# First cross attention: softmax by score bank, and the scaling by the inverse sums on ScalarE

### What does this kernel compute?

```python
xn = _layernorm(x, gamma_media, beta_media)          # context, (4, 1024, 256)
ln = _layernorm(latents, gamma_lat, beta_lat)        # latents, (4, 64, 256)
q = ln @ Wq + bq
kv_input = jnp.concatenate([xn, ln], axis=1)         # 1088 rows
kv = kv_input @ Wkv + bkv
k, v = jnp.split(kv, 2, axis=-1)
q, k, v = (to_heads(q), to_heads(k), to_heads(v))
q = q * DH ** (-0.5)
sim = jnp.einsum('bhid,bhjd->bhij', q, k)
attn = jax.nn.softmax(sim, axis=-1)
out = jnp.einsum('bhij,bhjd->bhid', attn, v)
out = out.transpose(0, 2, 1, 3).reshape(b, -1, INNER)
return out @ Wo + bo
```

### Which lines change?

Softmax parts by bank.

The maximum of a tile becomes three reductions, one per bank, and the first of them waits only for bank 0 (a new semaphore). The exponential becomes three instructions, one per bank, each with its own sum and its own signal; TensorE's scores of the next tile wait for each bank by itself. VectorE adds three sums instead of two and takes the reciprocal; the multiplication of the 1088 probabilities by it moves from VectorE to a ScalarE copy with a scale, which stands right behind the exponential in ScalarE's order. The load of the bias rows counts on another load's semaphore. The waits for inverse sums in a later attention that uses the same semaphore count from 16 on. The diff without the list of semaphores:

```diff
@@ -185,11 +185,11 @@
         rstd = sb("rstd", [P, KT])
         tiny = sb("tiny", [P, 64])
         nmax = sb("nmax", [P, TILES_D])
-        mx = sb("mx", [P, TILES_D])
-        mx2 = mx[:, :].rearrange("p (k a) -> p k a", a=2)
+        mx = sb("mx", [P, TILES_A, 3])
         pair_ones = sb("pair_ones", [P, 2 * DH1])
         sums = sb("sums", [P, TILES_D, 2])
         rinv = sb("rinv", [P, TILES_D])
+        sums_a = sums[:, :, :].rearrange("p k a -> p (k a)")[:, 0:3 * TILES_A].rearrange("p (k a) -> p k a", a=3)
         rowv = sb("rowv", [P, 4, 32])
         bq_scaled = tiny[:, 48:48 + H0]
         qb = sb("qb", [P, TILES_A])
@@ -401,7 +401,7 @@
             load_ctx(0)
             sp.dma_start(wkt0, wkt0_in.rearrange("(h p) n -> p h n", p=P)).then_inc(sem["wkt0"], 16)
             load_ctx(1)
-            sp.dma_start(rows[:, :], rows_in.partition_broadcast(P).rearrange("p a n -> p (a n)")).then_inc(sem["rows"], 16)
+            sp.dma_start(rows[:, :], rows_in.partition_broadcast(P).rearrange("p a n -> p (a n)")).then_inc(sem["wqkv"], 16)
             sp.dma_start(wqkv[:, :, :], wqkv_in.rearrange("(o p) n -> p o n", p=P)).then_inc(sem["wqkv"], 16)
             sp.dma_start(wproj[:, :, :], wproj_in.rearrange("(o p) n -> p o n", p=P)).then_inc(sem["wqkv"], 16)
             load_ctx(2)
@@ -737,10 +737,13 @@
                 if k >= 2:
 
                     act.wait_ge(sem["pt_psum"], 3 * (k - 1))
-                act.activation(prob[:, k % 2, 0:S].rearrange("p (j n) -> p j n", j=2), scores[:, 0:2, :], ACT.Exp,
-                               bias=nmax[:, k:k + 1], accum_out=sums[:, k, 0:1])
-                act.activation(prob[:, k % 2, S:S0], scores[:, 2, 0:N], ACT.Exp,
-                               bias=nmax[:, k:k + 1], accum_out=sums[:, k, 1:2]).then_inc(sem["exp_done"], 1)
+                for j, part in enumerate((slice(0, 512), slice(512, S), slice(S, S0))):
+                    act.activation(prob[:, k % 2, part], scores[:, j, 0:part.stop - part.start], ACT.Exp,
+                                   bias=nmax[:, k:k + 1], accum_out=sums_a[:, k, j:j + 1]).then_inc(sem["exp_done"], 1)
+
+            def scale_a(k):
+                act.wait_ge(sem["rinv_ready"], k + 1)
+                act.activation(prob[:, k % 2, :], prob[:, k % 2, :], ACT.Copy, scale=rinv[:, k:k + 1]).then_inc(sem["p_ready"], 1)
 
             def ot_evac(t, lo=0, hi=H0):
                 for h in range(lo, hi):
@@ -773,6 +776,8 @@
                     exp_a(k)
                 if k == 0:
                     lat_evac()
+                if k < TILES_A:
+                    scale_a(k)
                 if k == 4:
                     softplus()
                 if k in (12, 13):
@@ -1124,12 +1129,14 @@
                 v.tensor_copy(qb[:, lo:hi], bk(4 if lo == 0 else 3)[:, lo:hi])
 
             def max_a(k):
+                v.wait_ge(sem["s_first"], k + 1)
+                v.tensor_reduce(mx[:, k, 0:1], scores[:, 0, :], X, ALU.max)
                 v.wait_ge(sem["s_ready"], k + 1)
-                v.tensor_reduce(mx2[:, k, 0:1], scores[:, 0:2, :], XY, ALU.max)
-                link(v.tensor_reduce(mx2[:, k, 1:2], scores[:, 2, 0:N], X, ALU.max))
+                v.tensor_reduce(mx[:, k, 1:2], scores[:, 1, :], X, ALU.max)
+                link(v.tensor_reduce(mx[:, k, 2:3], scores[:, 2, 0:N], X, ALU.max))
                 if k == 0:
                     qb_evac(0, 4)
-                link(v.tensor_reduce(nmax[:, k:k + 1], mx2[:, k, :], X, ALU.max, negate=True))
+                link(v.tensor_reduce(nmax[:, k:k + 1], mx[:, k, :], X, ALU.max, negate=True))
 
                 v.tensor_scalar(nmax[:, k:k + 1], nmax[:, k:k + 1], qb[:, k:k + 1], qb[:, k:k + 1], ALU.subtract, ALU.add)\
                     .then_inc(sem["nmax"], 1)
@@ -1163,10 +1170,9 @@
 
             def norm_a(k):
 
-                v.wait_ge(sem["exp_done"], k + 1)
-                link(v.tensor_tensor(rinv[:, k:k + 1], sums[:, k, 0:1], sums[:, k, 1:2], ALU.add))
-                link(v.reciprocal(rinv[:, k:k + 1], rinv[:, k:k + 1]))
-                v.tensor_scalar(prob[:, k % 2, :], prob[:, k % 2, :], rinv[:, k:k + 1], None, ALU.mult).then_inc(sem["p_ready"], 1)
+                v.wait_ge(sem["exp_done"], 3 * (k + 1))
+                link(v.tensor_reduce(rinv[:, k:k + 1], sums_a[:, k, :], X, ALU.add))
+                v.reciprocal(rinv[:, k:k + 1], rinv[:, k:k + 1]).then_inc(sem["rinv_ready"], 1)
 
             def row_to_x(name):
 
@@ -1182,7 +1188,7 @@
 
                 if lo == 0:
 
-                    v.wait_ge(sem["wqkv"], 32)
+                    v.wait_ge(sem["wqkv"], 48)
                 for o in range(lo, hi):
                     ins = v.tensor_reduce(wscale[:, o:o + 1], wqkv[:, o, :] if o < 6 else wproj[:, o - 6, :], X, ALU.max,
                                           apply_absolute_value=True)
@@ -1277,7 +1283,6 @@
                     last[k]()
                 if k == TILES_A:
 
-                    v.wait_ge(sem["rows"], 16)
                     row_to_x("bo0")
             v.wait_ge(sem["vector_step"], steps[0])
             for t in range(T):
@@ -1809,8 +1814,6 @@
                 if k == 0:
 
                     pe.wait_ge(sem["q_done"], H0 + G + 2)
-                if k >= 1:
-                    pe.wait_ge(sem["exp_done"], k)
                 pe.wait_ge(sem["queries_lo"], k + 1)
 
                 passes = ((0, cols_hi[:, b % 2, :, :]), (0, cols_lo[:, lo_place[b], :, :]), (1, cols_hi[:, b % 2, :, :]))
@@ -1818,9 +1821,15 @@
                     if r == 0:
 
                         pe.wait_ge(sem["cols_lo"], 4 * b + 2 * (j + 1))
+                    if k >= 1:
+                        pe.wait_ge(sem["exp_done"], 3 * (k - 1) + 1 + j)
                     for n, (a, c) in enumerate((a, c) for a in range(3) for c in range(KC)):
                         part, columns = passes[a]
-                        mm(bk(j), qs[k % 2][:, part, c, :], columns[:, c, j * 512:(j + 1) * 512], start=n == 0, stop=n == 3 * KC - 1)
+                        ins = mm(bk(j), qs[k % 2][:, part, c, :], columns[:, c, j * 512:(j + 1) * 512], start=n == 0, stop=n == 3 * KC - 1)
+                    if j == 0:
+                        ins.then_inc(sem["s_first"], 1)
+                if k >= 1:
+                    pe.wait_ge(sem["exp_done"], 3 * k)
                 if r == 0:
 
                     pe.wait_ge(sem["latcols"], b + 1)
@@ -2213,7 +2222,7 @@
                 ins.then_inc(sem["sd_used"], 1)
                 if part == 3:
 
-                    pe.wait_ge(sem["rinv_ready"], n + 1)
+                    pe.wait_ge(sem["rinv_ready"], TILES_A + n + 1)
                     pe.transpose(bk(6 + n % 2)[:, P:2 * P], rinv_rep[:, n % 2, :], ident[:, :]).then_inc(sem["rinv_psum"], 1)
 
 
```

More of the change, by code:

```diff
@@ L83 @@
 SMALL = ("attn", "next", "wo1", "wq", "wk", "wv", "wo")
-LOADS = ("x", "cols", "rows", "wq0", "wkt0", "wvo0", "wqkv", "tables")
+LOADS = ("x", "cols", "wq0", "wkt0", "wvo0", "wqkv", "tables")
 EVENTS = LOADS + (
@@ L88 @@
     "lat_psum", "lat_done", "q_psum", "q_done", "f_psum", "ctx_normed", "prep_psum",
-    "prep_done", "latcols", "s_ready", "nmax", "exp_done", "p_ready", "pt_psum", "pt_done", "pv_done", "u_done",
+    "prep_done", "latcols", "s_first", "s_ready", "nmax", "exp_done", "p_ready", "pt_psum", "pt_done", "pv_done", "u_done",
     "wv_psum", "ot_done", "y0_psum", "x_done", "w_int", "small_psum", "small_done", "aux_in", "queries_hi", "queries_lo",
```

### What did one profiled run look like?

The page is one execution under the profiler, slowest core; times in us unless marked ns, Lnnn a source line. Parts: engine busy times, 40 slices in busy tenths (PEclk is TensorE's granted clock), DMA queues, the critical chain, the costliest instruction groups (busy, mean ns, idle before and its releaser), DMA issues.

```text
span 480.3 us, 8637 instructions
## 1 busy us (share of the span) xinstructions
PE 428.2 (89%) x3380; PEld 329.7 (69%) x3380; DVE 341.2 (71%) x848; ACT 206.3 (43%) x405; POOL 94.0 (20%) x120
## 2 busy tenths in 40 slices
PE   5999899999999999747689877999997987999984
PEld 2887788888888889323343535766775564899984
DVE  3884899978867641789851267899984768868772
ACT  1542753515622201157211056878870350557650
POOL 6145058681000000000000047416001000000000
PEclk8988999999999999896889997999999889999998
DMA  7991200000000200899072299542245000059600
GB/s 253 354 241 50 87 2 1 1 0 1 1 1 1 81 8 0 315 373 360 4 262 89 54 250 374 113 128 51 90 161 193 0 2 1 0 179 313 212 0 25
DMA packets 38602, 55.61 MB, mean 116 GB/s; under 512 B 1408, under 2 KB 31632, under 8 KB 38560
## 3 DMA queue, kind: packets, MB, share of 16 engines
q1 hardware_dynamic: 38560, 55.04, 36.5%
HBM read 54.77 MB, written 0.26 MB: 115 GB/s over the span
## 4 chain that ended last, share of the span: by engine, by line
PE 69%; DVE 16%; issue 8%; ACT 2%; DMA 2%; POOL 1%; SPq 0%; POOLq 0%; DVEq 0%
PE bank L1860 12%; PE scores L1823 10%; PE scores L2365 6%; PE scores L2194 3%; PE bank L2211 3%; PE scores L2179 3%; PE bank L2383 3%; PE bank L2194 3%; PE scores L1842 3%; PE scores L2383 2%; PE scores L1715 2%; DMA sb_ctx<-in_ctx 2%; DVE sb_wA L1503 2%; PE scores L2105 2%; PE bank L1876 2%
## 5 line engine op out<-in xcount | busy, mean ns | idle before, releaser
L1503 DVE CUSTOM_DVE_ANT_0 sb_wA<-scores,sb_maskb 128x1024 f32<-128x1024 f32 x32 | 38.9, 1217 | 5.0 <-PE scores L2179 5.0
L1823 PE MATMUL scores<-sb_cols_hi,sb_qs 128*128 128x512 f32 x128 | 40.8, 421 | 1.2 <-ACT sb_prob L742 0.9
L740 ACT ACTIVATE sb_prob<-scores,sb_nmax 128x1024 f32<-128x1024 f32 x16 | 17.8, 1112 | 54.8 <-DVE sb_nmax L1134 54.7
L1715 PE MATMUL scores<-sb_identb 128*128 128x512 bf16 x119 | 33.3, 443 | 7.7 <-DVE sb_arena_o L1391 5.8
L892 ACT ACTIVATE sb_wA<-sb_wA,sb_nmax 128x1024 f32<-128x1024 f32 x32 | 36.8, 1151 | 5.3 <-DVE sb_nmax L1503 4.3
L583 POOL TENSOR_TENSOR sb_rstd<-sb_var,sb_half 128x2 f32<-128x2 f32 (+1 forms) x5 | 3.9, 774 | 173.3 <-DVE sb_var L1027 123.7
L1128 DVE TENSOR_REDUCE sb_mx<-scores 128x1 f32<-128x1024 f32 x16 | 19.6, 1223 | 17.0 <-PE scores L1828 17.0
L1715 PEld LDWEIGHTS scores<-sb_identb 128*128 128x128 bf16 x119 | 13.0, 111 | 25.0 <-issue 13.8
L1823 PEld LDWEIGHTS scores<-sb_cols_hi,sb_qs 128*128 128x128 f32 x128 | 24.0, 197 | 7.2 <-ACT sb_prob L742 1.2
L1860 PE MATMUL bank<-sb_pt,sb_ctx 128*128 128x256 f32 x128 | 29.0, 379 | 0.0
L1860 PEld LDWEIGHTS bank<-sb_pt,sb_ctx 128*128 128x128 f32 x128 | 23.7, 190 | 2.9
(11 more groups left out here) (518 smaller groups left out, 1147.0 us busy)
## 6 DMA issues: line engine op xcount, KB each, us to landing
sb_ctx<-in_ctx SPq DMA_DIRECT2D x6, 1024.0 KB, 8.5
sb_xnt<-in_ctxt SPq DMA_DIRECT2D x32, 128.0 KB, 6.2
sb_ring<-in_w1b SPq DMA_DIRECT2D x4, 1024.0 KB, 8.6
sb_ring<-in_w2b SPq DMA_DIRECT2D x4, 1024.0 KB, 11.7
sb_wA<-in_w1b SPq DMA_DIRECT2D x4, 1024.0 KB, 5.0
sb_wA<-in_w2b SPq DMA_DIRECT2D x4, 1024.0 KB, 7.6
sb_ring<-in_w2a SPq DMA_DIRECT2D x3, 1024.0 KB, 7.6
sb_ring<-in_w1a SPq DMA_DIRECT2D x2, 1024.0 KB, 7.4
```

The source lines that it names most:

```text
L1503: v.tensor_tensor_reduce(smd[:, k % SCORE_BUFFERS, :], pair, maskb[:, :], -1.0 / 16.0, -MASKED * 100.0, ALU.add, ALU.min, nmax[:, k:k + 1] ...
L1715: mm(bank, identb[:, :], identb[:, :].unsqueeze(1).broadcast_to([P, 4, P]), start=True, stop=True)
L1823: mm(bk(j), qs[k % 2][:, part, c, :], columns[:, c, j * 512:(j + 1) * 512], start=n == 0, stop=n == 3 * KC - 1)
```

### What were the times without the change?

| what | value |
|---|---|
| median of three runs | 477.32 us (476.68 to 478.75) |
| profiled execution: its time | 481.97 us |
| profiled execution: span of the profile | 480.3 us |
| TensorE busy, share of the span | 428.2 us, 89% |
| VectorE busy | 341.2 us, 71% |
| ScalarE busy | 206.3 us, 43% |
| maximum over banks 0 and 1 (L1128), 16 times | mean 1223 ns |
| exponential over banks 0 and 1 (L740), 16 times, accumulator reads listed apart | 17.8 us |
| copies of the transposed parts (L1145), 32 times | mean 681 ns |

### What happened to the run time?

New time over old: 1.0074, so slower.

| | before | changed |
|---|---|---|
| median of 11 runs | 477.42 us (475.19 to 480.72) | 481.77 us (479.20 to 485.23) |
| ratio to before | | 1.0074, 95% interval 1.0046 to 1.0101 |
| profiled execution, span | 480.3 us | 481.5 us |
| VectorE busy | 341.2 us | 328.4 us |
| ScalarE busy | 206.3 us | 229.2 us |

The two profiled spans stand closer than the medians, as the profiled execution of before (481.97 us) was a slow one for its kernel, in part through TensorE's granted clock: it was 0.50 from 34 to 40 us there and 1.00 in the same stretch of the changed kernel. That half clock cost the execution of before about 2.8 us (twelve score products 5.49 us against 3.03 us one tile earlier, the last four 0.73 against 0.40).

The account below looks back on a forecast made before the run. TensorE was taken to bound the kernel where the change acts. A gain of 1.3 us at the start less 0.3 us lost at three changes of batch entry left 1.0 us: 476.3 us, range 474.3 to 478.6.

Parts of the forecast that it names:

- TensorE bounds this stage and gains only at the start, 1.3 us: While the pipeline fills, TensorE's waits shrink by 1.3 us; elsewhere it is busy throughout, so a shorter softmax chain gains nothing.
- The wait of the scores for the last exponential: At the start, TensorE's 0.9 us in two places before overwriting score banks; predicted to vanish with banks handed back singly.
- The further 0.4 us: At the start, the shorter wait for VectorE's copies of transposed parts, behind the maximum; predicted to vanish.
- The price of the scaling on ScalarE: Per tile, ScalarE gets an estimated 1.2 us plus a short wait for inverse sums; VectorE loses 0.79 us.
- The slack of the last piece: Before bank 1 of the next tile, the last column piece's 0.9 us of slack just used up; 0.3 us lost in all.
- The delay: On ScalarE, scaling ahead of the last column piece's copy makes that piece about 1.8 us later, before VectorE's earlier start.
- The relief: VectorE, freed of the scaling, starts the step of the last column piece 0.6 to 0.9 us earlier.
- The way to slower: Without VectorE's earlier start, three batch-entry changes stall 0.9 us each, 2.7 against 1.3 gained: 478.7 us; slower had chance 0.12.

### Why was the prediction wrong?

**The main cause.** The kernel became slower because the scaling of the probabilities by their inverse sums was put on ScalarE ahead of the copies of the next context pieces. Moved behind those copies, with every instruction kept, it gave 477.57 us instead of 481.77, a ratio to before of 0.9982 (0.9941 to 1.0023); alone, without the softmax by bank, it gave 482.40 us (1.0093, 1.0051 to 1.0135). The traces bear the difference out: from the first score product of tile 2 to the end of the stage the changed kernel took 154.56 us and the one with the scaling behind the pieces 148.72 (39.62 to 194.18 us, 39.85 to 188.57), as long as the kernel before with its 148.65. Of these 5.8 us, 4.4 to 4.5 lie around tile 4 (2.53 us of waiting, 1.9 us lost at half clock after it), 1.0 at the change to the third batch entry and 0.3 at that to the fourth.

**TensorE bounds this stage and gains only at the start, 1.3 us: about right.** The wait of the scores for the last exponential, 0.9 us, vanished. The further 0.4 us, a wait for a copy of a transposed part, did not: 0.35 us of it stand in the changed kernel too. From the first score product of tile 0 to that of tile 2 the changed kernel took 12.77 us and the kernel before 16.64, of which about 2.8 are the half clock of that one execution: 1.1 us gained, by estimate. The softmax by bank with the scaling left on VectorE took 475.47 us, a ratio of 0.9938 (0.9890 to 0.9987), so that half of the change is a gain, between 0.6 and 5.3 us by the interval; the waits of TensorE account for about 1 us of it, and the rest is not explained.

**The price of the scaling on ScalarE: right.** The estimate was 1.2 us a tile; the traces show 1.20 us, against 0.79 us on VectorE. The page "ScalarE: Activation LUTs" of the Trainium skill gives, under "What ACT_TABLE_LOAD costs", about 280 ns and 0.833 ns an element for an instruction with one operand per partition, 1.19 us by estimate for 1088 elements; the trace agrees.

**The slack of the last piece, "just used up", 0.3 us lost in all: the step that failed.** A batch entry takes four steps, one for each of its tiles; in the third and fourth, four pieces of context columns are made for the next entry, and before the change the low part of the last one was ready 0.9 us before TensorE wanted it. The prediction set 1.8 us of delay in the fourth step of a batch entry, by the scaling ahead of that piece on ScalarE, against these 0.9 us of slack and 0.6 to 0.9 us by which a relieved VectorE would begin that step earlier. The delay was sized well: from the start of tile 3's maximum to the finished low part it took 5.4 us before (56.34 to 61.77) and 7.4 us after (53.73 to 61.09), 1.9 more. The relief came out with the wrong sign. Counted from the end of the scores of tile 3, the maximum began 0.9 us later in the kernel before (55.47, 56.34) and 2.5 us later in the changed one (51.20, 53.73). By the prediction's own sum, 1.9 us of delay and 1.7 us of later start (2.53 less 0.87) less 0.9 us of slack make 2.7 us, against 2.53 us of waiting measured. The same displacement happens one step earlier, and it was overlooked there: in the third step too ScalarE scales before it copies a piece. VectorE needs that piece for its next instruction, idled 2.42 us for it, and held its statistics and the next maximum behind it. VectorE had less work and got to the maximum later, as it runs its instructions in their order. With the scaling behind the pieces in that third step alone, the idle time was 0.64 us and TensorE's wait 0.78 us instead of 2.53: the 1.75 us of difference are what the displaced piece of the third step cost. Nor was a relief of 0.6 to 0.9 us there to be had: with the scaling behind the pieces in both steps the maximum of tile 3 began 0.75 us after the scores (51.41, 52.16), hardly earlier than the 0.87 us before. The page "TensorE: Matmul & The Clock Gate" of the Trainium skill says, under "Architectural detail: the array is 16× 32×32, not 1× 128×128", that ScalarE's and VectorE's queues are strictly first in, first out; the traces of the change agree, with VectorE's 2.42 us in front of statistics that did not need the piece.

**The way to slower was named, but priced too low.** It had 0.9 us of stall at each of three changes of batch entry, 2.7 us, if the relief failed to arrive, and 478.7 us in the end. In place of three equal stalls there was one large loss, 2.53 us of waiting, and smaller ones of 1.0 and 0.3 us at the two later changes of batch entry. And there was a second cost that the sum did not have: after the wait TensorE's granted clock fell to 0.50 from 61.9 to 65.3 us, and products that take 2.7 us at a granted clock of 1.00 took 1.9 us longer. The range of 474.3 to 478.6 us was too narrow by that, with the slow side left at 0.12.

### What carries over to other kernels?

A move to an engine with much idle time (ScalarE was busy for 9.13 of the 20 us from 80 to 100 us in the kernel before) costs nothing on average and can still cost much at one place: read what comes after it in that queue and who waits for that, in every step that does something special and not only in the last one, as a delay of 1.2 us in one in-order queue can hold unrelated work in the next and come back larger. The page "Perfetto Trace Analysis" of the Trainium skill, under "Optimizing Scalar/DVE Operations", says both that work may go to ScalarE where VectorE is saturated and that breaking up instructions may let work finish sooner where ScalarE and VectorE are not saturated but cause bubbles on other engines. Here the softmax by bank alone gave a ratio of 0.9938, and the move to ScalarE alone 1.0093 at the place chosen.

### What did the runs show of the hardware?

TensorE's clock has two levels here, 2.4 GHz (granted clock 1.00) and 1.2 GHz (0.50). In the two kernels that waited longest ahead of bank 1 of tile 4, it fell after the wait: at 61.9 us in the changed kernel (2.53 us of waiting, products again from 61.14 us) and at 65.1 us in the one with the move to ScalarE alone (2.1 us, products again from 64.44 us); the mean from 62 to 80 us was 0.91 in both. It stayed at 1.00 there in the kernel that waited 0.78 us and in the three that did not wait. A fall can also come with hardly any idle time: in the profiled execution of before the clock fell at 33.4 us, among 64 products of one column each and ahead of a wait of 0.31 us, and was 0.50 until 40.2 us. It fell at the end of these products or within 0.3 us behind them in three of the four experiments too (at 33.4, 34.4 and 34.7 us), while the changed kernel and the one with the scaling behind the pieces in both steps, with the same products, kept 1.00 there. Why one execution falls and another does not is left open.
